# Smaller first loads and a new order of high and low parts in an eight-core graph-attention kernel

**Profile.** How to read it: one execution, slowest core, us unless ns; L and a number is a source line. 1 busy time by engine, 2 the same in 40 slices (tenths; PEclk the granted TensorE clock), 3 DMA queues, 4 the chain that set the end, 5 groups by cost and what they waited for, 6 DMA issues and landing times.

```text
span 415.3 us, 5701 instructions; the slowest of 8 cores (410.0 to 415.3 us)
## 1 busy us (share of the span) xinstructions
PE 390.5 (94%) x1780; PEld 323.1 (78%) x1780; DVE 265.6 (64%) x292; ACT 165.3 (40%) x189; POOL 197.4 (48%) x114
## 2 busy tenths in 40 slices
PE   4999989998999999899999999899999989989992
PEld 4878878876888888688888888688888867868881
DVE  1478977767646484764646484764646366998824
ACT  3552321364342527234241526335251605655520
POOL 0587942389543617455353618445352604751110
PEclk9799999999999999999999999999999999989997
DMA  6982000010000001200000001200000000000000
GB/s 186 316 282 76 2 2 2 0 50 2 0 2 0 0 2 51 77 1 25 2 0 2 0 0 53 78 1 25 2 0 2 0 1 2 25 27 1 0 2 26
DMA packets 4780, 13.73 MB, mean 33 GB/s; under 512 B 528, under 2 KB 784, under 8 KB 4752
## 3 DMA queue, kind: packets, MB, share of 16 engines
q1 hardware_dynamic: 4608, 13.11, 9.8%
q10 hardware_dynamic: 144, 0.26, 0.3%
HBM read 13.11 MB, written 0.26 MB: 32 GB/s over the span
## 4 chain that ended last, share of the span: by engine, by line
PE 88%; DVE 5%; issue 3%; ACT 2%; DMA 2%; DVEq 0%; ACTq 0%
PE ps_o L384 20%; PE ps_ring L327 14%; PE ps_ring L353 13%; PE ps_ring L375 13%; PE ps_ring L332 7%; PE ps_ring L357 7%; PE ps_ring L379 6%; PE ps_ring L298 4%; PE ps_o L469 2%; DMA logits<-wk_t 2%; DVE keymax L981 1%; PE ps_misc L464 1%; DVE logits L967 1%; DVE z_lo L1016 1%; DVE z_lo L1010 1%
## 5 line engine op out<-in xcount | busy, mean ns | idle before, releaser
L850 POOL TENSOR_TENSOR logits<-logits,maxes 128x1024 f32<-128x1024 f32 x25 | 61.2, 2462 | 110.0 <-DVE keymax L981 60.6
L678 ACT ACTIVATE z_hi<-ps_ring 128x1024 fp32r<-128x1024 f32 (+1 forms) x35 | 29.1, 854 | 107.4 <-PE ps_ring L379 107.4
L951 DVE TENSOR_TENSOR qk_lo<-ps_ring,qk_hi 128x1024 fp32r<-128x1024 f32 (+1 forms) x34 | 34.7, 1034 | 57.5 <-ACT qk_hi L646 57.5
L1002 DVE TENSOR_TENSOR p_lo<-logits,p_hi 128x1024 fp32r<-128x1024 f32 x32 | 46.5, 1473 | 6.7 <-ACT p_hi L667 6.7
L1010 DVE TENSOR_TENSOR z_lo<-ps_ring,z_hi 128x1024 fp32r<-128x1024 f32 (+1 forms) x35 | 34.6, 1006 | 23.3 <-ACT z_hi L678 23.3
L967 DVE TENSOR_TENSOR logits<-ps_ring,bias 128x1024 f32<-128x1024 f32 (+1 forms) x39 | 39.5, 1028 | 14.6 <-PE ps_ring L357 14.2
L646 ACT ACTIVATE qk_hi<-ps_ring 128x1024 fp32r<-128x1024 f32 (+1 forms) x34 | 29.0, 871 | 38.9 <-PE ps_ring L332 38.9
L981 DVE TENSOR_TENSOR keymax<-keymax,logits 128x512 f32<-128x512 f32 x48 | 39.1, 814 | 6.8 <-DVE logits L967 4.0
L661 ACT ACTIVATE logits<-logits 128x1024 f32<-128x1024 f32 x32 | 33.9, 1059 | 18.0 <-DVE logits L997 11.7
L375 PE MATMUL ps_ring<-p_hi,xa_hi 128*128 128x512 f32 x128 | 39.9, 393 | 0.8 <-ACT p_hi L667 0.7
L375 PE MATMUL ps_ring<-p_hi,xa_lo 128*128 128x512 f32 x128 | 39.5, 390 | 0.0
(11 more groups left out here) (155 smaller groups left out, 714.6 us busy)
## 6 DMA issues: line engine op xcount, KB each, us to landing
staging<-x_t SPq DMA_DIRECT2D x4, 512.0 KB, 5.6
bias<-adj_t SPq DMA_DIRECT2D x4, 512.0 KB, 14.1
wo_raw<-wout SPq DMA_DIRECT2D x8, 256.0 KB, 2.6
logits<-wv SPq DMA_DIRECT2D x4, 512.0 KB, 10.3
staging<-x_n SPq DMA_DIRECT2D x4, 512.0 KB, 3.2
logits<-wk_t SPq DMA_DIRECT2D x3, 512.0 KB, 10.7
logits<-wk_t SPq DMA_DIRECT2D x2, 256.0 KB, 6.7
wo_raw<-wq_t ACTq DMA_DIRECT2D x1, 256.0 KB, 6.7
```

Of the source, the lines that this page charges most:

```text
L850: pool.tensor_tensor(tile, tile, maxes[h][:, :].unsqueeze(1).to_broadcast([P, WIDE // R, R]), ALU.subtract).then_inc(shifted, 1)
L951: done = dve.tensor_tensor(lo, ps[:, banks, :].rearrange("p t (h r) -> p t h r", h=2), hi, ALU.subtract)
L1002: dve.tensor_tensor(p_lo[h][:, :, :].rearrange("p s e -> p (s e)"), logits_of(i, h)[:, :], p_hi[h][:, :, :].rearrange("p s e -> p (s e)"), ...
```

**Timings so far.**

| what | value |
|---|---|
| median of 3 runs (lowest, highest) | 417.59 us (416.33, 418.51) |
| the profiled execution: its own time, its span (slowest core) | 416.96 us, 415.3 us |
| spans of the eight cores | 410.0, 413.9, 414.5, 410.6, 412.4, 412.7, 411.9, 415.3 us |
| TensorE matmuls busy | 390.5 us (94%) |
| VectorE, ScalarE, GpSimd busy | 265.6, 165.3, 197.4 us |
| share of TensorE in the chain of waits that ended last | 88% |
| 0 to 10 us: TensorE busy, granted clock, DMA share (core 7) | 4.37 us, 0.92, 0.69 |
| 10 to 20 us: the same | 10.00 us, 0.74, 0.98 |
| 340 to 370 us: TensorE busy, granted clock, VectorE busy | 27.57 us, 0.95, 24.73 us |
| 405 to 416 us: TensorE busy, VectorE busy | 2.38 us, 4.97 us |
| first product of stage M: start on core 7, and TensorE's wait before it on cores 7, 1, 0 and 4 | 9.10 us; 3.7, 3.1, 0.7, 0.6 us |

**Computes.**

```python
q = (x @ Wq).reshape(h, n, d)
k = (x @ Wk).reshape(h, n, d)
v = (x @ Wv).reshape(h, n, d)
a = einsum('hnd,hmd->hnm', q, k) * d ** -0.5
a = a + adj + adj
mask = adj == 0.0
a = where(mask, -1000000.0, a)
a = softmax(a, axis=-1)
a = where(mask, 0.0, a)
out = einsum('hnm,hmd->hnd', a, v)
out = out.transpose(1, 0, 2).reshape(n, h * d) @ Wout
return layernorm(x + out)
```

**Patch.** The sums and the instructions' results stay the same; what changes is the size of the first loads, and the order and place of pieces.

- Wq and the first block of Wk are loaded and cut in halves (by contraction block e), and stage M runs its products half by half. Two more warm-up matmuls are issued once the first half of Wk is in.
- Q, S and Z can be issued as a high part (passes that need only the high cuts of the late operand) and a low part, with the transposes of the maxima between them.
- GpSimd's cuts of Wv wait until VectorE's maxima of an earlier item are done.
- The cut of the next x (`cut_xn`) moves ahead on ScalarE and GpSimd, ahead of the second tile's exponentials and sums. `cut_z(0, 1)` moves ahead of the next item's exponentials.
- Around the last item of the last pair: the last Q/S/Z order is split by parts, the first shift of item 12 moves from GpSimd to VectorE, both Y stages of pair 2 stand together ahead of `stage_z(BY_DVE, 1)`, and the additions of both follow one another.
- The last Y goes to four PSUM banks, one for each output half and head, so that each product finishes for itself; the sums for the last softmax come between the two halves of the last O.

```diff
...
-    BY_POOL_TILES = 2 * BY_DVE + 1
+    BY_POOL_TILES = 2 * BY_DVE
     STEPS = 2 * CP
     WARM_UPS = 8
 
-    wk_pieces = [(0, slice(0, 1)), (0, slice(1, 2))] + [(c, slice(0, 2)) for c in range(1, CP)]
+
+    wk_pieces = [(0, slice(0, 1), slice(e, e + 1)) for e in range(T)] + [(0, slice(1, 2), slice(0, T))]
+    wk_pieces += [(c, slice(0, 2), slice(0, T)) for c in range(1, CP)]
...
+    def y_last(s, h):
+        return ps[:, 2 * s + h, 0:d]
...
         def load_wo(h):
             if h:
                 sp.wait_ge(wo_lo_ready, h)
             else:
-                sp.wait_ge(wq_lo_ready, 1)
+                sp.wait_ge(wq_lo_ready, T)
...
         def load_wk(piece):
-            c, blocks = wk_pieces[piece]
-            sp.dma_start(wk_raw[c][:, blocks], wk_t[c, :, blocks]).then_inc(wk_in[piece], 16)
+            c, blocks, es = wk_pieces[piece]
+            sp.dma_start(wk_raw[c][:, blocks, es], wk_t[c, :, blocks, es]).then_inc(wk_in[piece], 16)
...
@@ -240,9 +245,10 @@
         load_wk(0)
         load_wk(1)
         load_wk(2)
+        load_wk(3)
         load_xt(0)
-        load_wk(3)
         load_wk(4)
+        load_wk(5)
         for c in range(CP):
...
@@ -283,13 +289,19 @@
             pe.wait_ge(const_steps, 2)
             for _ in range(WARM_UPS):
                 pe.matmul(ps_m[:, 0:P], ident[:, :], ident[:, :], start=True, stop=True)
+            pe.wait_ge(wk_in[0], 16)
+            for _ in range(WARM_UPS // 4):
+                pe.matmul(ps_m[:, 0:P], ident[:, :], ident[:, :], start=True, stop=True)
 
         def stage_m(c):
             f = fill("m", c)
             claim(f, 1)
-            for piece, (pair, blocks) in enumerate(wk_pieces):
-                if pair != c:
-                    continue
+            for blocks in (slice(0, 1), slice(1, 2)) if c == 0 else (slice(0, 2),):
+
+                def landed(e):
+
+                    return next(n + 1 for n, (pair, part, es) in enumerate(wk_pieces)
+                                if pair == c and part == blocks and es.start <= e < es.stop)
 
                 def m_of(t):
                     return half_of(f, t).rearrange("p (k e) -> p k e", k=2)[:, blocks]
@@ -298,21 +310,22 @@
                     return pe.matmul(m_of(t), (wq_hi, wq_lo)[a][:, e, t * P:(t + 1) * P],
                                      (wk_hi, wk_lo)[b][c % 2][:, blocks, e, :], **kw)
 
-                pe.wait_ge(wq_hi_ready, 1)
-                pe.wait_ge(wk_hi_ready, piece + 1)
-                for a in range(2):
-                    if a:
-                        pe.wait_ge(wq_lo_ready, 1)
+                for e in range(T):
+                    pe.wait_ge(wq_hi_ready, e + 1)
+                    pe.wait_ge(wk_hi_ready, landed(e))
                     for t in range(T):
-                        for e in range(T):
-                            product(t, a, 0, e, start=a == e == 0, stop=False)
-                pe.wait_ge(wk_lo_ready, piece + 1)
-                for t in range(T):
-                    for e in range(T):
+                        product(t, 0, 0, e, start=e == 0, stop=False)
+                for e in range(T):
+                    pe.wait_ge(wq_lo_ready, e + 1)
+                    for t in range(T):
+                        product(t, 1, 0, e, start=False, stop=False)
+                for e in range(T):
+                    pe.wait_ge(wk_lo_ready, landed(e))
+                    for t in range(T):
                         done = product(t, 0, 1, e, start=False, stop=e == T - 1)
             done.then_inc(filled, 1)
...
-        def stage_q(i, k):
+        def stage_q_high(i, k):
             p, c = divmod(i, CP)
             f = fill("q", i, k)
             claim(f, 0)
...
+        def stage_q_low(i, k):
+            p, c = divmod(i, CP)
+            f = fill("q", i, k)
...
-        def stage_s(i, h):
+        def stage_q(i, k):
+            stage_q_high(i, k)
+            stage_q_low(i, k)
...
-        def stage_z(i, h):
+        def stage_s(i, h):
+            stage_s_high(i, h)
+            stage_s_low(i, h)
...
+        def stage_z(i, h):
+            stage_z_high(i, h)
+            stage_z_low(i, h)
...
+        def last_y_product(s, h, e, a, b, **kw):
+            return y_product(LAST, h, y_last(s, h), s, e, a, b, **kw)
+
         def stage_last_y():
 
-            p = LAST
             pe.wait_ge(wo_lo_ready, H)
             pe.wait_ge(evicted, fill("z", ITEMS - 1, 1) + 1)
-
-            def product(s, h, e, a, b, **kw):
-                return y_product(p, h, ps[:, s, h * d:(h + 1) * d], s, e, a, b, **kw)
-
-            for e in range(T):
-                pe.wait_ge(o_hi_ready, LAST + e + 1)
+            pe.wait_ge(o_hi_ready, LAST + 1)
+            for h in range(2):
                 for s in range(ST):
-                    for h in range(2):
-                        for b in range(2):
-                            product(s, h, e, 0, b, start=e == h == b == 0, stop=False)
-                pe.wait_ge(o_lo_ready, LAST + e + 1)
+                    for b in range(2):
+                        last_y_product(s, h, 0, 0, b, start=b == 0, stop=False)
+            pe.wait_ge(o_lo_ready, LAST + 1)
+            for h in range(2):
                 for s in range(ST):
-                    for h in range(2):
-                        done = product(s, h, e, 1, 0, start=False, stop=e == T - 1)
-                    if e == T - 1:
-                        done.then_inc(y_ps, 1)
+                    last_y_product(s, h, 0, 1, 0, start=False, stop=False)
+            pe.wait_ge(o_hi_ready, LAST + 2)
+            for h in range(2):
+                for s in range(ST):
+                    for b in range(2):
+                        last_y_product(s, h, 1, 0, b, start=False, stop=False)
+                    pe.wait_ge(o_lo_ready, LAST + 2)
+                    last_y_product(s, h, 1, 1, 0, start=False, stop=True).then_inc(y_ps, 1)
 
         warm_up()
         stage_m(0)
@@ -520,8 +552,9 @@
         spread_maxes(0, 0)
         stage_s(CP, 1)
         transpose_keymax(0, 1)
-        stage_q(CP + 1, 0)
+        stage_q_high(CP + 1, 0)
         spread_maxes(0, 1)
+        stage_q_low(CP + 1, 0)
         stage_q(CP + 1, 1)
...
@@ -561,41 +594,43 @@
         stage_o(i - 1, 1)
         stage_s(g, 0)
         stage_z(i, 0)
+        stage_z_high(i, 1)
         transpose_keymax(LAST, 0)
-        stage_z(i, 1)
+        stage_z_low(i, 1)
+        stage_s_high(g, 1)
         spread_maxes(LAST, 0)
-        stage_s(g, 1)
+        stage_s_low(g, 1)
         stage_o(i, 0)
-        stage_o_high(i, 1)
+        stage_o(i, 1)
         transpose_keymax(LAST, 1)
-        stage_o_low(i, 1)
+        stage_z_high(BY_DVE, 0)
         spread_maxes(LAST, 1)
-        stage_z(BY_DVE, 0)
+        stage_z_low(BY_DVE, 0)
         sum_probs(LAST - 1)
         stage_y(LAST - 1, 0)
+        stage_y(LAST - 1, 1)
         stage_z(BY_DVE, 1)
-        stage_y(LAST - 1, 1)
         for i in range(BY_DVE + 1, ITEMS):
             for j in range(2):
                 stage_z(i, j)
                 stage_o(i - 1, j)
         stage_last_o(0)
+        sum_probs(LAST)
         stage_last_o(1)
-        sum_probs(LAST)
         stage_last_y()
...
-        act.dma_start(wq_raw[:, :, :], wq_t).then_inc(wq_in, 16)
+        for e in range(T):
+            act.dma_start(wq_raw[:, e, :], wq_t[:, e, :]).then_inc(wq_in[e], 16)
         act.wait_ge(const_steps, 3)
         act.activation(table_warm[:, :], ones[:, :], ACT.Exp)
         cut_wk(0)
-        cut_wq()
+        cut_wq(0)
         cut_wk(1)
+        cut_wq(1)
         cut_wk(2)
+        cut_wk(3)
         cut_xt(0)
         cut_m(0)
-        cut_wk(3)
+        cut_wk(4)
         cut_m(1)
         cut_q(0, 0)
-        cut_wk(4)
+        cut_wk(5)
         cut_m(2)
         cut_q(0, 1)
         cut_m(3)
@@ -723,13 +761,13 @@
         cut_p(0, 0)
         copy_maxes(0, 1)
         cut_q(CP + 1, 0)
-        cut_q(CP + 1, 1)
         exps(0, 1)
         cut_p(0, 1)
+        cut_q(CP + 1, 1)
         cut_z(0, 0)
+        cut_z(0, 1)
         exps(1, 0)
         cut_p(1, 0)
-        cut_z(0, 1)
...
@@ -744,10 +782,10 @@
                 copy_maxes(p - 1, 1)
                 exps(i, 0)
                 cut_p(i, 0)
+                cut_xn(p - 1)
                 exps(i, 1)
                 cut_p(i, 1)
                 cut_q(g, 1)
-                cut_xn(p - 1)
                 cut_o(p - 2)
                 cut_wo(p - 2, 1)
             else:
@@ -771,17 +809,17 @@
         cut_p(i, 1)
         cut_q(g, 1)
         cut_z(i, 0)
+        cut_xn(LAST)
+        cut_z(i, 1)
         copy_maxes(LAST, 0)
-        cut_z(i, 1)
-        cut_xn(LAST)
         exps(BY_DVE, 0)
         cut_p(BY_DVE, 0)
-        copy_maxes(LAST, 1)
         cut_o(LAST - 1)
         cut_wo(LAST - 1, 1)
+        copy_maxes(LAST, 1)
+        cut_z(BY_DVE, 0)
         exps(BY_DVE, 1)
         cut_p(BY_DVE, 1)
-        cut_z(BY_DVE, 0)
         for i in range(BY_DVE + 1, ITEMS):
             exps(i, 0)
```

(108 more changed lines are left out.)

**Effect.** Change in run time: -2.6%.

The changed kernel took 406.61 us (median of 4 runs, 406.13 to 407.37) and the kernel before 417.45 us beside it. The ratio is 0.9742, 95% interval 0.9712 to 0.9772. The forecast was 407.6 us. On a second chip, where all the experiments ran, the same two kernels took 404.91 us and 416.12 us, ratio 0.9730 (0.9709 to 0.9750). Two runs of the experiments, in which cores of one die ran at a lower granted clock and took 5 and 12% longer, are left out of their medians and ratios.

The account below looks back on a forecast made before the run. TensorE bounds the kernel, idle about 25 of 415.3 us, so only waits can be won. Terms 2.5 + 1.2 + 2.8 + 3.5 + 1.7 = 11.7 us, less 1.7 us, gave 407.6 us, range 402.5 to 412.5 us.

Parts of the forecast that it names:

- the place of the cut of the next x: Two waits of the Y stages, 1.7 us each, from the late cut of O: 2.8 of 3.4 us won with x cut earlier.
- The end: After the last O: with a bank for each product the first addition can start about 2 us earlier, 1.7 us counted.
- The start: TensorE's 3.7 us wait for the cut of Wq: halves land and are cut earlier, warm-ups fill part; 2.5 us.
- The wait at 53 us for the low cut of Q: 1.5 us wait beside a VectorE maximum stretched while GpSimd cuts Wv; with that cut later, 1.2 us won.
- The last pair: Maxima's 2.0 us covered by Z and S high parts, 2.0 us for Y's additions vanish; 3.5 us together.
- 1.7 us taken off for waits that come up elsewhere: Deduction of 1.7 us from the summed gains, as VectorE is busy 24.73 of 30 us before 370 us and gets another shift.
- way to a slower time: Delayed Wv cuts hold back logits reusing their buffers and VectorE falls behind in last pair: about 420 us; chance of slower 0.03.

**Why the prediction was right.**

The forecast was 10 us of gain (407.6 us); 10.8 us were measured on the first chip and 11.2 us on the second. The main cause is the one it named: TensorE's work stayed the same (390.5 us busy before, 391.7 us after), and the waits inside the span of the slowest core went from about 25 us to about 13.5 us. Profiles of the kernel before are of the first chip, and the experiments ran on the second; what a part is worth was found by putting that part alone back and comparing the ratios to the kernel before.

The largest single part is the place of the cut of the next x, which now starts 3.7 us earlier in the schedule. Before, GpSimd's cut of x ran for 2.4 us beside VectorE's cut of P, which then took 3.32 us instead of 1.22 us and held up the low cut of O, so that two Y stages waited 1.7 us each. With only that part put back, the kernel took 408.8 us (ratio 0.9813 to the kernel before, against 0.9730 for the whole change), both waits returned and the cut of P took 3.33 us again. The part is worth 3.5 us; the forecast had 2.8 us. The Trainium skill, page "SBUF — State Buffer", section "SBUF: two separate sides", says that a VectorE operation with two SBUF inputs and a GpSimd operation that reads SBUF share a pair of ports as an exclusive lock: the one that starts first has it for its whole instruction. This case's trace agrees: the cut of P ended 1.08 us after GpSimd's cut had ended, about the time it takes by itself.

The end. The forecast had 1.7 us from additions that can start earlier. With only the end put back the kernel took 407.3 us (0.9781), 2.1 us more than the changed kernel by the ratios. The span behind the last O fell from 11.9 to 8.7 us, 0.8 to 0.9 us of it because the sums moved ahead of the last O. The mechanism was as forecast, and a part it did not name is in the gain: the low cut of O no longer waits for the weights, and the statistics no longer stand between the additions.

The start. The forecast had 2.5 us from halves that land and are cut sooner. With only the start put back the kernel took 406.8 us (0.9773), 1.8 us more by the ratios, of which some 0.6 us lie far behind the start (the way between the Y stages of the first two pairs, and the end) for a reason that is not known. What the new start gives is evenness, and not a sooner start for all: the spans of the eight cores differed by 3.9 to 4.5 us with the old start and by 1.0 to 2.6 us with the changed kernel; the first Q started between 13.3 and 17.5 us on the eight cores before (first chip), and after the change between 14.7 and 16.5 us on the first chip and between 14.1 and 16.0 us on the second, and only the slowest counts. The latest first Q of the eight cores varies from one execution to the next: it started at 15.8 to 17.1 us in the six profiles with the new start, and at 17.5 and 17.3 us in the two with the old one. Whether the two more warm-up products had a part in it was not tried by itself.

The wait at 53 us for the low cut of Q. The forecast had 1.2 us of the 1.5 us for GpSimd's later Wv cuts. The wait is gone, but that credit was wrong: without the new wait of the Wv cuts the kernel takes 404.95 us against 404.91 us, and the 1.5 us do not return. With the start alone put back they do not return either. Only these two parts act ahead of 53 us, and the kernel before, which has neither, shows the wait; so each is enough by itself. That is concluded and was not tried with both put back in the changed kernel. What decides is whether GpSimd's first Wv cut falls into VectorE's two maxima (4.56 us for the two before) or behind them (2.41 us).

The last pair is the term that was mis-sized: 3.5 us forecast. The two waits it named went, 2.0 us for the maxima and 2.0 us for the additions of Y. But VectorE was given one more shift and both additions in one row, and three waits for its low cut of P came in their place, 0.51, 0.65 and 0.95 us; with the order put back they were gone. In all three the cut ran beside one of GpSimd's sums and took 2.16 to 2.31 us for 1.21 us; without these 0.95 to 1.1 us it would, by an estimate from these times, have been ready before TensorE needed it. With the order put back two such cuts were as long, 2.30 and 2.31 us, and nobody waited for them. So it took both, a late start and the overlap, and which of the moved pieces brings them together was not tried. The part is worth 1.1 us on a core with a full clock, and about 2.4 us on a core whose clock fell behind the 2.0 us wait; the times put it at 1.6 us, with intervals that overlap. The forecast's 1.7 us taken off for waits that come up elsewhere was right in kind, and belonged here.

The parts add up to 1.8 + 3.5 + 2.1 + 1.6 = 9.0 us of 11.2 us. Some 1.5 us more is the wait at 53 us, which no single part put back brings again, and the first pair's reordering gives 0.3 us (from the first Q of the second pair to the first O 34.27 us before and 34.00 us after): there a wait of 0.7 us and one of 1.3 us were exchanged for one of 1.1 us and one of 0.35 us. The last 0.4 us are within the uncertainty, since each single part is known only to 1.2 to 1.6 us.

That the sum came so near is in part luck. The forecast added its parts up to 11.7 us, and for the same parts and the first pair the experiments and profiles give 10.8 us: the last pair was 1.9 us and the start 0.7 us too high, the cut of x 0.7 us, the end 0.4 us and the wait at 53 us 0.3 us too low, and the first pair's 0.3 us had no term. These errors cancel in part, and the flat 1.7 us taken off did the rest.

The forecast's way to a slower time did not come about: the held-back Wv cuts cost nothing that can be measured, and VectorE's lateness in the last pair cost less than the waits it replaced.

**What to carry to other kernels.**

When the bounding engine is 94% busy, list its waits one by one, and ask of each which instruction of a helper engine was stretched and by whom; moving one GpSimd operation of 2.4 us ahead by 3.7 us, into a gap of VectorE, was worth more than any other part here (3.5 us, for two Y stages). A wait removed by giving VectorE more to do in its busiest stretch comes back in part, so credit it only with what VectorE has free there. When several parts act on one wait, putting back one at a time can show nothing for each, and the sum of the single effects falls short of the whole.

**What the runs showed of the hardware.**

A granted clock of 0.81 was not expected. In the first profile of the changed kernel all eight cores ran at it from about 23 us on, for some 7 to 15 us, and core 3 took 2.1 us longer there (46.19 us from the first Q to the first Q of the second pair, against 44.10 us on the slowest core of the second chip with the same kernel). The seven other profiles of this study do not show such a stretch, that of the same code among them. Of a run without a profile only the mean clock of each core is known: in one, with the old start put back, cores 4 to 7 had 0.81 to 0.82 and took 452 to 456 us, and cores 0 to 3 had 0.99 to 1.00 and took 402 to 404 us; in one with the end put back cores 4 and 5 had 0.91, and 6 and 7 had 0.98. The Trainium skill, page "TensorE: Matmul & The Clock Gate", section "Seeing it yourself", describes a third state at 13/16 of the clock, a limit by current that takes a whole die once three of its cores run dense matmuls, and says that it is held while the load lasts. The level agrees, and the run with cores 4 to 7 at 0.81 to 0.82 fits the rest. But in the profile it ended while TensorE was still fully busy, and the kernel then ran at full clock for over 360 us, and seven profiles with eight busy cores do not show it; there the measurement differs from the page.

A wait of TensorE of 2.0 us was followed by a lower clock on some cores and not on others of the same execution: with the last pair's order put back, cores 1, 3 and 5 had a mean granted clock of 0.76 to 0.77 from 355 to 362 us (part of it at the lower level, 1.2 GHz), and core 6, with the same wait, had 1.00. In the kernel before, cores 2, 6 and 7 lost 1.2 to 1.3 us in the same way behind this wait, and core 4 lost 1.6 us behind the 1.7 us wait for the maxima; cores 0, 1, 3 and 5, with the same waits, lost nothing. A wait of that length can thus cost 1.2 to 1.6 us more than itself.
